# Taking the filler matmuls out of two feed-forward stages of an attention and feed-forward kernel on eight cores

**Profiler page.** The page is one execution under the profiler, slowest core; times in us unless marked ns, Lnnn a source line. Parts: engine busy times, 40 slices in busy tenths (PEclk is TensorE's granted clock), DMA queues, the critical chain, the costliest instruction groups (busy, mean ns, idle before and its releaser), DMA issues.

```text
span 160.7 us, 2797 instructions; the slowest of 8 cores (159.2 to 160.7 us)
## 1 busy us (share of the span) xinstructions
PE 142.6 (89%) x959; PEld 88.0 (55%) x959; DVE 116.7 (73%) x304; ACT 92.2 (57%) x221; POOL 65.0 (40%) x115
## 2 busy tenths in 40 slices
PE   6589997999999989999949995999999898989880
PEld 2156666677666654464436483687776545446230
DVE  5784967648855549788996979787996606875992
ACT  8244296768866753361543483887885693445330
POOL 7412046495535751303862433042370220189600
PEclk9977999999999996999996599999999999999999
DMA  6710000000000000000000000000000000000011
GB/s 106 235 49 0 0 0 4 2 0 8 0 0 0 4 0 0 0 4 0 0 2 0 0 0 0 4 0 0 6 0 0 0 4 0 2 0 4 2 30 33
DMA packets 1678, 2.01 MB, mean 13 GB/s; under 512 B 128, under 2 KB 1280, under 8 KB 1664
## 3 DMA queue, kind: packets, MB, share of 16 engines
q1 hardware_dynamic: 1664, 1.83, 4.5%
HBM read 1.57 MB, written 0.26 MB: 11 GB/s over the span
## 4 chain that ended last, share of the span: by engine, by line
PE 64%; DVE 17%; ACT 9%; issue 4%; DMA 3%; POOL 1%; SPq 1%; DVEq 0%
PE ps L223 9%; PE ps L362 8%; PE ps L413 7%; PE ps L394 6%; PE ps L375 5%; DVE rmax L570 4%; DMA const_in<-const 3%; PE ps L737 3%; ACT probs L495 2%; PE ps L391 2%; PE ps L767 2%; PE ps L335 2%; PE ps L331 2%; PE ps L332 2%; PE ps L390 2%
## 5 line engine op out<-in xcount | busy, mean ns | idle before, releaser
L570 DVE TENSOR_REDUCE rmax<-ps 128x2 f32<-128x512 f32 (+1 forms) x56 | 36.6, 687 | 10.4 <-PE ps L366 5.1
L495 ACT ACTIVATE probs<-ps 128x384 f32<-128x384 f32 (+1 forms) x64 | 33.3, 542 | 14.6 <-PE ps L391 7.5
L223 PE MATMUL ps<-zeros_h 128*128 128x512 bf16 x103 | 34.1, 440 | 1.4 <-POOL zeros_h L156 1.4
L647 POOL TENSOR_TENSOR km<-qk,const_in 96x512 fp32r<-96x512 f32 (+1 forms) x13 | 16.0, 1234 | 35.1 <-DVE qk L551 18.2
L362 PE MATMUL ps<-km,qk 96*128 96x512 f32 x56 | 23.3, 469 | 1.7 <-DVE qk L551 1.5
L257 POOL TENSOR_TENSOR rstd<-veps,minus_half 128x2 f32<-128x2 f32 x8 | 5.8, 722 | 35.2 <-DVE veps L252 35.1
L413 PE MATMUL ps<-probs,vx 128*32 128x256 f32 (+1 forms) x256 | 17.8, 358 | 0.0
L223 PEld LDWEIGHTS ps<-zeros_h 128*128 128x128 bf16 x103 | 9.4, 111 | 10.4 <-issue 5.9
L394 PE MATMUL ps<-qk,km 128*128 128x256 f32 x64 | 13.8, 313 | 0.7 <-ACT probs L495 0.7
L656 POOL TENSOR_SCALAR_AFFINE_SELECT probs<-probs 128x256 f32<-128x256 f32 x30 | 11.4, 406 | 6.5 <-ACT probs L495 6.4
L394 PEld LDWEIGHTS ps<-qk,km 128*128 128x128 f32 x64 | 10.3, 192 | 6.0 <-ACT probs L495 2.3
(11 more groups left out here) (147 smaller groups left out, 282.8 us busy)
## 6 DMA issues: line engine op xcount, KB each, us to landing
wf_in<-weights_f SPq DMA_DIRECT2D x1, 436.0 KB, 6.3
wb_in<-weights_b SPq DMA_DIRECT2D x1, 389.0 KB, 6.8
X<-x_in SPq DMA_DIRECT2D x2, 128.0 KB, 3.9
wa_in<-weights_a SPq DMA_DIRECT2D x1, 256.0 KB, 4.6
y_out<-X SPq DMA_DIRECT2D x2, 128.0 KB, 1.9
const_in<-const SPq DMA_DIRECT2D x1, 194.5 KB, 4.7
```

Source lines behind the costliest of these rows:

```text
L223: nc.tensor.matmul(S["ps"][0:rows, bank, :], S["zeros_h"][:, 0:rows], S["zeros_h"][:], start=True, stop=True)
L495: act.activation(probs[:, u % 2, i, 0:cols], ST[i % 2][:, 0:cols], ACT.Exp, scale=scale).then_inc(S["ex"], 1)
L570: dve.reduce_max(rmax[:, u % 2, t, heads], MX[n % 3][:, 0:cols].rearrange("p (i k) -> p i k", k=keys), AX).then_inc(S["red"], 1)
L647: pool.tensor_tensor(km[0:SL, g, 0:n, :], qk[0:SL, g, 1, :].bitcast(F32).unsqueeze(1).broadcast_to([SL, n, T]), S["const"]["head_rows"][0: ...
```

**Starting point.**

| | before |
|---|---|
| median time of 3 runs | 163.0 us (162.81 to 163.29) |
| span of the profiled execution | 160.7 us (slowest core; 159.2 to 160.7 over the cores) |
| TensorE busy | 142.6 us (89%), 959 matmuls |
| of it fillers (L223) | 34.1 us, 103 matmuls |
| VectorE busy | 116.7 us (73%) |
| ScalarE busy | 92.2 us (57%) |
| GpSimd busy | 65.0 us (40%) |
| mean granted TensorE clock, cores 0 to 3 and 4 to 7 | 0.972 and 0.956 |

**Reference program.**

```python
def _layernorm(x, axis=-1, eps=1e-05):
    m = jnp.mean(x, axis=axis, keepdims=True)
    v = jnp.var(x, axis=axis, keepdims=True)
    return (x - m) / jnp.sqrt(v + eps)

def _L0_attn_a_ref(x, w_qkv, w_out):   # 16 heads of 8, causal; T = 256
    ...
    att = jnp.einsum('bhqd,bhkd->bhqk', q, k) * scale
    att = jnp.where(causal[None, None], att, -jnp.inf)
    att = jax.nn.softmax(att, axis=-1)
    y = jnp.einsum('bhqk,bhkd->bhqd', att, v)
    ...
    return jnp.einsum('btc,fc->btf', y, w_out)

def _L0_ffn_ref(x, ...):
    def _coupling_net(h, w1, b1, w2, b2, w3, b3, w4, b4):   # 128 -> 128 -> 64 -> 32 -> 1
        h = _gelu(h @ w1 + b1)
        h = _gelu(h @ w2 + b2)
        h = _gelu(h @ w3 + b3)
        return jax.nn.sigmoid(h @ w4 + b4)
    ...
    global_context = x.mean(axis=1, keepdims=True)
    gf = _global_net(global_context, gc_w1, gc_b1, gc_w2, gc_b2, gc_w3, gc_b3)
    out = x
    for _ in range(NUM_CYCLES):                             # 3
        tf = _coupling_net(out, cn_w1, cn_b1, cn_w2, cn_b2, cn_w3, cn_b3, cn_w4, cn_b4)
        combined = 0.7 * gf + 0.3 * tf
        coupling = BASE_COUPLING + adaptive_range * (combined - 0.5) * 2.0
        out = out + coupling * _twist(out)
    return out

x = L0_attn_a_x
x = x + _L0_attn_a_ref(_layernorm(x, axis=-1), ...)
x = x + _L0_ffn_ref(_layernorm(x, axis=-1), ...)
x = x + _L0_attn_b_ref(_layernorm(x, axis=-1), ...)         # not causal, with biases
x = x + _L0_ffn_ref(_layernorm(x, axis=-1), ...)
return x
```

**Change tried.** All fillers between the instructions of the two feed-forward stages that write bank 0 are taken out: 15 in `feed_forward` for each of the two passes, 11 behind it in pass 0 and 14 behind it in pass 1, 55 of 103 in all. The other 48, which write banks 2 and 6, stay; so does every other instruction, in its order.

```diff
@@ feed_forward(p)
             ff.turn_u(0, 1)
-            busy(0, 1)
-            busy(0, 1)
             ff.layer2(0, 1)
-            busy(0, 2)
             ff.layer3(0, 1)
-            busy(0, 2)
             ff.turn(1)
             ff.layer4(0, 1)
-            busy(0, 2)
             ff.layer1(1)
...
             ff.gate_layer(1, 1)
-            busy(0, 1)
             ff.layer3(0, 2)
             ff.layer3(1, 0)
             ff.gate_layer(1, 2)
-            busy(0, 1)
             ff.layer4(0, 2)
             ff.layer4(1, 0)
-            busy(0, 5)
@@ pass 0, behind feed_forward(0)
-        busy(0, 9)
         ffs[0].turn_u(1, 1)
-        busy(0, 2)
         ffs[0].layer2(1, 1)
         att.turn_x(NB, att.MX[2])
         busy(2, 1)
@@ pass 1, behind feed_forward(1)
         ffs[1].turn_u(1, 1)
-        busy(0, 2)
         ffs[1].layer2(1, 1)
-        busy(0, 2)
         ffs[1].layer3(1, 1)
-        busy(0, 2)
         ffs[1].layer4(1, 1)
-        busy(0, 4)
         ffs[1].turn_u(1, 2)
-        busy(0, 2)
         ffs[1].layer2(1, 2)
-        busy(0, 2)
         ffs[1].layer3(1, 2)
         ffs[1].layer4(1, 2)
```

**Forecast.** The prediction took the feed-forward stages as a chain between TensorE, ScalarE and VectorE, slowed by a lower TensorE clock without fillers, the first partly VectorE-bound: 163.0 + 3.5 + 1.5 + 0.5 - 0.5 = 168.0 us, range 164.8 to 171.5.

**Effect.** Change in run time: +3.7%.

| | before | after |
|---|---|---|
| median time | 163.07 us (162.81 to 163.29, 4 runs) | 169.02 us (168.70 to 169.46, 4 runs) |
| span of the profiled execution, by core | 159.2 to 160.7 us | 164.4 to 166.9 us |
| TensorE busy, all / fillers L223 | 142.6 / 34.1 us | 139.3 / 17.6 us |
| mean granted TensorE clock, by core | 0.955 to 0.978 | 0.840 to 0.869 |

The ratio is 1.037 (95% interval 1.0342 to 1.0398): the kernel is 6 us slower. TensorE lost 16.5 us of fillers and is yet only 3.3 us less busy, since its other matmuls take longer. A single execution in which the cores of one die ran slower than usual counts in a median but not in a ratio, so the two can differ by a few tenths of a per cent.

A forecast was written before the change was run, and what follows sets the result against it.

The forecast's parts named there:

- TensorE, idle half the time, would be granted a lower clock: Last stage: without 29 fillers (7.3 us), some 11.5 us of real work stay in 22 us, so the clock falls.
- The last stage, forecast at +3.5 us: Last feed-forward stage: low clock on two thirds of 11.5 us of matmuls adds about 4 us, less 0.5 saved.
- The saving, forecast at 0.5 to 1 us in each stage: Both feed-forward stages: only fillers longer than the ScalarE step they cover cost time, 0.5 to 1 us each stage.
- The sum: Whole kernel: 163.0 + 3.5 (last stage) + 1.5 (first stage) + 0.5 (attention behind it) - 0.5 = 168.0 us.
- the 14 fillers which stand together are free: They end at 75.27; the transpose behind them needs u_stream, which VectorE finishes at 75.22, so little is saved.
- The first stage and the attention behind it, forecast at +1.5 and +0.5 us: First stage, partly VectorE-bound (busy 20.16 of 23 us): +1.5 us; attention starting before the clock is back: +0.5.
- the clock would hold through short holes (161.5 us): Rival, both stages: clock holds or returns fast, only savings of about 1.5 us stay; chance of faster 0.08.
- The low stretch of before at 86 to 88 us: Kernel before: TensorE clock 0.50, the 1.2 GHz level, soon after two idle gaps of over a microsecond.

**Why the prediction was right in direction and range, and which terms were off.**

The main cause of the 6 us is the lower TensorE clock. Without the fillers the granted clock fell from 1.00 to about 0.58 in the last feed-forward stage and from 0.93 to 0.53 in the first, and with the matmuls the chain through the stage became longer, in the last stage by 4.2 us. The forecast was 168.0 us (164.8 to 171.5) with 0.87 for slower; 169.0 us was measured.

**That TensorE, idle half the time, would be granted a lower clock: held, and shown.** With all 55 fillers in place but 8 columns long instead of 512, the kernel took 168.8 us and had the low clock in both stages (0.54 at 61 to 84 us and 0.58 at 142 to 163, slowest core). So neither the instructions nor their weight loads help, only the columns streamed. The Trainium skill names this cause on its page "TensorE: Matmul & The Clock Gate", in "Part 1: The HAM clock gate": "the default state is throttled, and activity releases the throttle"; the trace agrees, with 0.50 and 1.00 as the levels it shows.

**The last stage, forecast at +3.5 us (4 for the clock, less 0.5 saved): mis-sized, it is +4.2.** From one and the same transpose to the last update it took 37.9 us before on every core and 42.1 us after on seven of eight. With only the last stage's fillers taken out (those of the first in place) the kernel was 4.1 us slower than before. The low clock costs about the 4 us that were forecast, so the missing part is mostly the saving, which hardly exists in this stage.

**The saving, forecast at 0.5 to 1 us in each stage: this step failed in the last stage.** Its last cycle, from the transposes to layer 4, takes 2.95 us with whole fillers and 2.94 with fillers of half the length, at the same full clock: the next matmul waits for a Gelu that ends with the two fillers beside it. A filler stood in front of a matmul that was ready in two places of the kernel before. A layer 3 started at 146.11 us, though its Gelu had ended at 145.91; that is at most 0.2 us. A layer 4 started at 147.32, and could have by about 147.0, but the u_stream behind it had to wait for VectorE's own work up to 148.25 in any case. The chain of waits of the kernel before gives 9% to L223 in the whole kernel, which looks like a saving of many microseconds: where a filler and a Gelu run side by side, the chain names the one that ends last, and behind it stands the other, nearly as long.

In the first stage the saving is there, on the cores whose clock is low in it. Two whole fillers take 1.06 us at the low clock, against 0.59 at the full one, and outlast the Gelu of 0.47 beside them. With fillers of half the length and the same clock on the core throughout, the way from the first stage to the second attention took 30.85 us in place of 31.74; on a core with the full clock up to 84 us the difference was 0.15. What taking them out whole saves there was not measured by itself; the 2.4 us below are the clock's cost less that saving.

The sum took half a microsecond off twice, once within the last stage and once at its end, where it has no name and may be the first stage's. Without either it would have been 169.0 us. That this is the measured time to a tenth is luck, as the first stage's terms are made up otherwise.

**That the 14 fillers which stand together are free: held.** In the kernel after, TensorE waits 2.62 us for VectorE's u_stream in their place.

**The first stage and the attention behind it, forecast at +1.5 and +0.5 us: the total a little low, the make-up wrong.** With only the first stage's fillers taken out, the kernel was 2.4 us slower. But in the trace most cores lost little there: up to the start of the second attention six of the eight needed 31.7 to 32.1 us, against 31.1 to 31.7 on six cores of before. Those six of before had a low stretch of their own around the start of that attention (0.50 at 86 to 88 us on the profiled one), four of them a short one near 62 us too, and the two without either needed only 29.1. Without fillers the clock falls at 61 to 64 us on every core and comes back to stay between 80 and 87 (on one core 0.50 once more from 87 to 91). So the low time was made longer, but also moved: the attention's start now runs at full clock on most cores. The rest comes from two cores, which took 32.9 and 33.0 us up to the second attention. On the other six the clock was 1.00 for a few microseconds in between, as at 72 to 73 us; on these two it stayed at 0.50. They then had a second low stretch, between 98 and 104 us, that the other six did not have: their attention took 31.2 us against 29.3 to 29.9, 1.3 us or more. As the time is that of the slowest core, those two set it.

**That the clock would hold through short holes (161.5 us): did not happen.** In the last stage it had fallen by 141.0 us, behind holes no longer than 0.56 us. The low stretch of before at 86 to 88 us, from which the forecast had drawn, came behind holes of 1.12 and 1.45 us.

Why those two cores and not others have the late low stretch was not tried and stays open. Two cores of the kernel before have one too, at 97 to 101 us, so it is not new; which core it meets changes from kernel to kernel.

**What to carry to other kernels.**

Before taking out work that nobody reads, ask of every piece whether the next useful instruction waits for something else anyway, start to start; if so, it costs next to nothing, whatever the chain of waits puts down to it. Look at this at both clocks, as a filler that just fits beside a Gelu at the full clock outlasts it at the low one. Then ask what clock the remaining matmuls would be granted: here 55 fillers, nearly free, bought 6 of 169 us. Measure such a change by stretches on every core, as a clock that falls at other moments on other cores acts on the slowest one and is not seen in a single trace.

**What the runs showed of the hardware.**

- A few holes of half a microsecond came before a fall of the clock: on the slowest core without fillers the holes ahead of the fall at 141.0 us were 0.46, 0.16 and 0.56 us. The kernel before had the first two as well, and in the third a pair of fillers; its clock stayed at 1.00. Over the 4 us up to 140 TensorE had still been busy for 3.38.
- Fillers of half the length kept about half of the time (166.1 us, between 163.1 and 169.0), but not the same on each core: the granted clock over 136 to 158 us was 0.63 to 0.92 with 256 columns, 1.00 on every core with 512.
- At the low clock a pair of fillers of 512 columns takes 1.06 us and at the full one 0.59, so the same filler holds up the chain at one clock and not at the other.
- The same code on eight cores is granted different clocks in one execution: the way from the first feed-forward stage to the second attention took 29.1 us before on two cores and 31.1 to 31.7 on six. With the first stage and all ahead of it the same, two cores had the full clock from 60 to 134 us in the kernel that lacks only the last stage's fillers, and none in the kernel before.
- A VectorE operation can end some 0.45 us late beside GpSimd. In the last stage of before, the two u_stream operations took 0.86 and 0.81 us, and each ended 0.15 us after a GpSimd tensor_tensor (at 149.18 and 149.91 us, after 149.03 and 149.76). With fillers of 256 columns, on a core where GpSimd's tensor_tensor was over sooner (0.15 us before the end of the first), the same two took 0.41 and 0.35. The pair took 1.59 us before and 1.55 after, so it is no part of the difference. The Trainium skill, page "SBUF — State Buffer", section "SBUF: two separate sides", calls the port pair of the two engines "an exclusive lock, not a bandwidth split"; the trace agrees, with 0.15 us from GpSimd's end to VectorE's, and no run here tried it by itself.
